# Layer-1 attention scores from one folded projection, with the key bias as a row term

### What is the reference?

```python
# x: (128, 32, 128), cond: (128, 128)
h = film(rmsnorm(x, norm1_w), cond, film1_w, film1_b)   # eps = 1e-6
Q = h @ q_w + q_b
K = h @ k_w + k_b
V = h @ v_w + v_b
scores = einsum('bnd,bmd->bnm', Q, K) * D ** (-0.5)
out = einsum('bnm,bmd->bnd', softmax(scores), V)
x = x + (out @ proj_w + proj_b)
```

### What was edited?

The scores no longer use separate Q and K. Once, at the start of phase 1, TensorE computes Wq times Wk transposed, a column Wq bk and a column Wk bq into `wqk`. Then Q K^T = (h Wqk + (Wk bq)^T) h^T + (h Wq bk) 1^T: one projection for a group instead of two, and one more set of small matmuls that starts each score sum with the key bias as a term that is constant along a row. As the scores read `h` itself, GpSimd's next writing of that buffer waits for them. The bias row goes onto the folded values (each softmax row sums to one), so that the update of phase 2 adds to `X` in place and GpSimd's `keep` goes. The mean square is scaled in ScalarE's squaring, and its epsilon is added by ScalarE instead of VectorE.

```diff
 # GpSimd, add_shift
                 elif phase == 2:
-                    pool.wait_ge(qkv1_ready, 3 * (g + 1))
+                    pool.wait_ge(s1_ready, g + 1)
...
 # GpSimd, attention1
-                keep(2, g, p)
...
 # VectorE, update
-                else:
-                    dve.wait_ge(xg_ready, gg + 1)
+                elif phase == 2:
+                    dve.wait_ge(x_updated, gg + 1)
+                    dve.tensor_tensor(X[:, x_group(g), :], by_tile(y_ps[:, :]), X[:, x_group(g), :],
+                                      ALU.add).then_inc(x_updated, 1)
+                else:
+                    dve.wait_ge(xg_ready, gg + 1 - NG)
                     dve.tensor_tensor(X[:, x_group(g), :], by_tile(y_ps[:, :]), by_tile(xg[:, p, :]),
                                       ALU.add).then_inc(x_updated, 1)
...
 # VectorE, move_v1, mean_square
-                dve.wait_ge(qkv1_ready, 3 * g + 3)
+                dve.wait_ge(qv1_ready, 2 * g + 2)
...
-                dve.tensor_copy(Vs[:, p, 0:GN], bank[4][:, :]).then_inc(v1_moved, 1)
-
-            def mean_square(gg, p):
-
-                dve.wait_ge(ssq_ready, gg - 2 * NG - 2)
-                wait(dve, rstd_ready, gg - 1)
-                dve.tensor_scalar(v_sb[:, p, :], ssq[:, p, :], 1.0 / D, 1e-6, ALU.mult, ALU.add).then_inc(v_ready, 1)
+                dve.tensor_tensor(by_tile(Vs[:, p, 0:GN]), by_tile(bank[4][:, :]), biases(2), ALU.add).then_inc(v1_moved, 1)
...
 # VectorE, mlp, phase 1, first step
                         update(0, 7, 1)
+                        dve.wait_ge(wqk_ready, 1)
+                        dve.tensor_copy(wqk[:, :], bank[6][:, 0:D + 2]).then_inc(wqk_copied, 1)
                         return
...
 # ScalarE, sum_squares, move_qk1
-                    act.wait_ge(v_ready, gg - 1)
                 for t in tiles:
-                    last = act.activation(squares[:, t, :], X[:, x_tile(gg, t), :], ACT.Square, accum_out=ssq[:, p, t:t + 1])
+                    last = act.activation(squares[:, t, :], X[:, x_tile(gg, t), :], ACT.Square, scale=D ** -0.5,
+                                          accum_out=ssq[:, p, t:t + 1])
                 if tiles[-1] == TG - 1:
                     last.then_inc(ssq_ready, 1)
-
-            def move_qk1(g, p, which):
-
-                act.wait_ge(qkv1_ready, 3 * g + which + 1)
-                if which == 0:
-                    act.activation(Qs[:, p, :], bank[2][:, :], ACT.Identity, bias=c("q1b")).then_inc(qk1_moved, 1)
-                else:
-                    act.activation(Ks[:, p, :], bank[3][:, :], ACT.Identity, bias=c("k1b")).then_inc(qk1_moved, 1)
+                    act.wait_ge(ssq_ready, gg - 2 * NG - 2)
+                    act.wait_ge(rstd_ready, gg - 1)
+                    act.activation(v_sb[:, p, :], ssq[:, p, :], ACT.Identity, bias=eps1[:, :]).then_inc(v_ready, 1)
+
+            def move_q1(g, p):
+
+                act.wait_ge(qv1_ready, 2 * g + 1)
+                act.activation(Qs[:, p, :], bank[2][:, :], ACT.Identity, bias=wqk[:, D + 1:D + 2]).then_inc(q1_moved, 1)
...
 # TensorE, qkv1, scores1, and the fold in the second step of phase 1
-                pe.matmul(bank[2][:, :], w("q1"), h[:, p, :], start=True, stop=True).then_inc(qkv1_ready, 1)
-                pe.matmul(bank[3][:, :], w("k1"), h[:, p, :], start=True, stop=True).then_inc(qkv1_ready, 1)
+                pe.matmul(bank[2][:, :], wqk[:, 0:D], h[:, p, :], start=True, stop=True).then_inc(qv1_ready, 1)
...
                 for t in range(TG):
-                    for b in range(TB):
-                        at = slice(P * t + L * b, P * t + L * (b + 1))
-                        last = pe.matmul(bank[7][L * b:L * (b + 1), L * t:L * (t + 1)], Qs[:, p, at], Ks[:, p, at],
-                                         start=True, stop=True)
+                    for n in range(2):
+                        for b in range(TB):
+                            at = slice(P * t + L * b, P * t + L * (b + 1))
+                            to = bank[7][L * b:L * (b + 1), L * t:L * (t + 1)]
+                            if n == 0:
+                                pe.matmul(to, h[:, p, at], wqk[:, D:D + 1].broadcast_to([D, L]), start=True, stop=False)
+                            else:
+                                last = pe.matmul(to, Qs[:, p, at], h[:, p, at], start=False, stop=True)
                 last.then_inc(s1_ready, 1)
...
+            def fold_qk():
+                pe.wait_ge(o_used, 2 * NG)
+                pe.matmul(bank[6][:, 0:D + 1], w("q1T"), w("k1T", 0, D + 1), start=True, stop=True)
+                pe.matmul(bank[6][:, D + 1:D + 2], w("k1T"), c("q1b"), start=True, stop=True).then_inc(wqk_ready, 1)
```

More of the change, by code:

```diff
@@ L42 @@
 W_NAMES = [("Wt", 6 * D), ("film1", 2 * D), ("film2", 2 * D), ("Wproj", D), ("v1", D), ("proj1", D),
-           ("Wqkv", 3 * D), ("W1_0", FF), ("W2_0", FF), ("q1", D), ("k1", D), ("W1_1", FF), ("W2_1", FF)]
+           ("Wqkv", 3 * D), ("W1_0", FF), ("W2_0", FF), ("q1T", D), ("k1T", D + 1), ("W1_1", FF), ("W2_1", FF)]
 W_AT, W_ALL = {}, 0
@@ L49 @@
 C_NAMES = [("bt", 6), ("g1", 1), ("be1", 1), ("g2", 1), ("be2", 1), ("bq", 1), ("bk", 1), ("bv", 1), ("b1_0", NC),
-           ("n1", 1), ("n2", 1), ("f1b", 2), ("f2b", 2), ("q1b", 1), ("k1b", 1), ("v1b", 1), ("b1_1", NC)]
+           ("n1", 1), ("n2", 1), ("f1b", 2), ("f2b", 2), ("q1b", 1), ("v1b", 1), ("b1_1", NC)]
 C_AT, C_ALL = {}, 0
@@ L102, in build @@
         ssq, squares = sb("ssq", [P, 2, TG]), sb("squares", [P, TG, D])
+        eps1 = sb("eps1", [P, 1])
+        wqk = sb("wqk", [D, D + 2])
         gT = Kx
@@ L118, in build @@
         fold_ready, fold_copied, rows_ready = sem("fold_ready"), sem("fold_copied"), sem("rows_ready")
+        wqk_ready, wqk_copied = sem("wqk_ready"), sem("wqk_copied")
         stats_done, mv_done, v_ready, rstd_ready = sem("stats_done"), sem("mv_done"), sem("v_ready"), sem("rstd_ready")
@@ L138, in build @@
         rden_ready, o_used, ot_ready, ot_moved = (sem(n) for n in ("rden_ready", "o_used", "ot_ready", "ot_moved"))
-        qkv1_ready, qk1_moved, v1_moved, s1_ready, max1_ready, s1_used, p1_ready, den1_ready, rden1_ready, p1_scaled, pt1_ready, ssq_ready = (
-            sem(n) for n in ("qkv1_ready", "qk1_moved", "v1_moved", "s1_ready", "max1_ready", "s1_used", "p1_ready", "den1_ready",
+        qv1_ready, q1_moved, v1_moved, s1_ready, max1_ready, s1_used, p1_ready, den1_ready, rden1_ready, p1_scaled, pt1_ready, ssq_ready = (
+            sem(n) for n in ("qv1_ready", "q1_moved", "v1_moved", "s1_ready", "max1_ready", "s1_used", "p1_ready", "den1_ready",
                              "rden1_ready", "p1_scaled", "pt1_ready", "ssq_ready"))
@@ L454, in _ @@
             dve.memset(mv[:, :, :], 1e-5)
+            dve.memset(eps1[:, :], 1e-6)
             link(dve.memset(Vs[:, :, :], 1.0))
@@ L719, in attention1 @@
                 move_v1(g, p)
-                mean_square(2 * NG + g + 3, 1 - p)
                 if first:
@@ L728, in _ @@
             group_steps(dve, mlp(3), turns=2)
-            dve.wait_ge(xg_ready, 4 * NG)
+            dve.wait_ge(xg_ready, 3 * NG)
             for half in range(2):
@@ L901, in attention1 @@
                 sum_squares(2 * NG + g + 3, 1 - p, (0, 1))
-                move_qk1(g, p, 0)
-                move_qk1(g, p, 1)
+                move_q1(g, p)
                 sum_squares(2 * NG + g + 3, 1 - p, (2, 3))
             group_steps(act, mlp(1))
+            act.wait_ge(wqk_copied, 1)
             group_steps(act, attention1, first=2)
@@ L1132, in down, with qv1 @@
                 last.then_inc(y_ready, 1)
-            def qkv1(g, p):
+            def qv1(g, p):
                 pe.wait_ge(h_ready, 2 * NG + g + 1)
-                wait(pe, qk1_moved, 2 * g)
-                pe.matmul(bank[2][:, :], w("q1"), h[:, p, :], start=True, stop=True).then_inc(qkv1_ready, 1)
-                pe.matmul(bank[3][:, :], w("k1"), h[:, p, :], start=True, stop=True).then_inc(qkv1_ready, 1)
+                wait(pe, q1_moved, g)
+                pe.matmul(bank[2][:, :], wqk[:, 0:D], h[:, p, :], start=True, stop=True).then_inc(qv1_ready, 1)
                 wait(pe, v1_moved, g)
@@ L1142, in qkv1 @@
                                      start=True, stop=True)
-                last.then_inc(qkv1_ready, 1)
+                last.then_inc(qv1_ready, 1)
             def scores1(g, p):
-                pe.wait_ge(qk1_moved, 2 * g + 2)
+                pe.wait_ge(q1_moved, g + 1)
                 wait(pe, s1_used, g)
                 for t in range(TG):
-                    for b in range(TB):
-                        at = slice(P * t + L * b, P * t + L * (b + 1))
-                        last = pe.matmul(bank[7][L * b:L * (b + 1), L * t:L * (t + 1)], Qs[:, p, at], Ks[:, p, at],
-                                         start=True, stop=True)
+                    for n in range(2):
[6 more added lines that the diff above has]
```

(10 more changed lines are left out.)

### Where does the old version spend its time?

One profiled execution on the slowest core, in us unless ns is written; L12 is line 12 of the kernel. 1 busy time (PEld: TensorE's weight loads), 2 busy tenths in 40 slices (PEclk: granted clock), 3 DMA queues, 4 the chain that ended last, 5 costly groups with the idle time before them and its releaser, 6 DMA issues.

```text
span 264.2 us, 9848 instructions
## 1 busy us (share of the span) xinstructions
PE 241.1 (91%) x3708; PEld 178.9 (68%) x3708; DVE 171.9 (65%) x515; ACT 150.4 (57%) x338; POOL 161.6 (61%) x169
## 2 busy tenths in 40 slices
PE   0588787997999998999999999999999899999995
PEld 0546475876877876677777778657665577777775
DVE  3869996888889988445554452898899445541002
ACT  2368565667668659855454557357467555444440
POOL 7452453864856958776666666899999555543110
PEclk9999999999999999999999999999999999999999
DMA  6965323323344453430000000000000011001112
GB/s 214 317 217 130 94 78 99 126 59 118 118 134 117 114 129 82 147 95 0 2 0 0 0 0 0 4 2 0 0 0 2 0 42 41 16 24 42 40 40 82
DMA packets 17451, 18.00 MB, mean 68 GB/s; under 512 B 2321, under 2 KB 13073, under 8 KB 17297
## 3 DMA queue, kind: packets, MB, share of 16 engines
q1 hardware_dynamic: 16848, 15.67, 20.2%
q10 hardware_dynamic: 576, 1.98, 2.2%
HBM read 11.48 MB, written 4.59 MB: 61 GB/s over the span
## 4 chain that ended last, share of the span: by engine, by line
PE 61%; DVE 9%; POOL 8%; issue 7%; ACT 5%; DMA 4%; SPq 4%; ACTq 1%; POOLq 0%; DVEq 0%
PE bank L1130 22%; PE bank L946 18%; PE bank L990 5%; PE bank L1020 4%; PE bank L922 4%; POOL h L332 2%; PE bank L1041 2%; PE bank L1002 2%; ACT xhat L757 2%; DMA X<-x 2%; DMA values_scratch<-Vs 2%; SPq L251 2%; POOL rstd L398 2%; PE bank L970 1%; ACT squares L885 1%
## 5 line engine op out<-in xcount | busy, mean ns | idle before, releaser
L757 ACT ACTIVATE xhat<-X,shift,rstd 128x128 f32 (+1 forms) x96 | 40.2, 485 | 50.3 <-POOL shift L321 50.3
L1130 PE MATMUL bank<-W,Kx 128*128 128x128 f32 x512 | 59.6, 275 | 0.0
L1130 PEld LDWEIGHTS bank<-W,Kx 128*128 128x128 f32 x512 | 58.5, 192 | 1.0 <-issue 1.0
L946 PE MATMUL bank<-h,W 128*128 128x512 f32 x124 | 56.5, 595 | 0.1
L332 POOL TENSOR_TENSOR h<-hA,B 128x512 f32<-128x512 f32 x32 | 34.1, 1065 | 27.3 <-DVE hA L492 27.0
L812 ACT ACTIVATE Kx<-bank,col 128x512 f32<-128x512 f32 x64 | 39.0, 676 | 8.6 <-PE bank L946 8.6
L492 DVE TENSOR_TENSOR hA<-bank,A 128x512 f32<-128x512 f32 x32 | 21.7, 678 | 31.5 <-PE bank L922 16.4
L946 PEld LDWEIGHTS bank<-h,W 128*128 128x128 f32 x124 | 22.2, 190 | 21.8 <-issue 21.8
L340 POOL TENSOR_TENSOR Ss<-Sc,smax 128x512 f32<-128x512 f32 x16 | 16.8, 1050 | 26.9 <-DVE smax L514 26.7
L319 POOL TENSOR_TENSOR rstd<-v_sb,minus_half 128x4 f32<-128x4 f32 x24 | 24.6, 1026 | 11.9 <-DVE v_sb L477 6.8
L922 PEld LDWEIGHTS bank<-ident,xhat 128*128 128x128 f32 x128 | 15.6, 144 | 14.5 <-issue 10.0
(11 more groups left out here) (118 smaller groups left out, 394.2 us busy)
## 6 DMA issues: line engine op xcount, KB each, us to landing
values_scratch<-Vs SPq DMA_DIRECT2D x8, 288.0 KB, 2.5
Vx<-values_scratch SPq DMA_DIRECT2D x32, 72.0 KB, 2.0
gate<-gates_scratch SPq DMA_DIRECT2D x32, 64.0 KB, 2.1
gate<-gates_scratch SPq DMA_DIRECT2D x16, 128.0 KB, 2.6
out<-X SPq DMA_DIRECT2D x7, 256.0 KB, 2.3
Kx<-Ks SPq DMA_DIRECT2D x24, 64.0 KB, 1.9
W<-weights ACTq DMA_DIRECT2D x1, 1152.0 KB, 5.6
X<-x SPq DMA_DIRECT2D x4, 256.0 KB, 7.0
```

The source lines that it names most:

```text
L757: last = act.activation(xhat[:, p, P * t:P * (t + 1)], X[:, x_tile(gg, t), :], ACT.Identity, bias=shift[:, p, t:t + 1], scale=rstd[:, p, t ...
L946: last = pe.matmul(bank[2 + n][:, :], w(f"W1_{phase // 2}", n), h[:, p, :], start=True, stop=True)
L1130: last = pe.matmul(y[t // 2][:, P * t:P * (t + 1)], gT[:, p, n, P * t:P * (t + 1)], w(f"W2_{phase // 2}", n), start=(n == 0), stop=(n == N ...
```

### How fast was the old version?

| | |
|---|---|
| time, median of 3 runs | 265.29 us (265.17 to 267.44) |
| profiled execution: its own time | 266.06 us |
| profiled execution: span | 264.2 us |
| TensorE matmul (PE) busy | 241.1 us, 91% |
| TensorE weight load (PEld) busy | 178.9 us, 68% |
| VectorE (DVE) busy | 171.9 us, 65% |
| GpSimd (POOL) busy | 161.6 us, 61% |
| ScalarE (ACT) busy | 150.4 us, 57% |
| granted TensorE clock | full in every slice |

### What was predicted before the run?

TensorE was to bound layer-1 attention at about 4.1 us a group, VectorE close behind: 4.9 us gained over eight groups, less 0.4 us for folding and 0.6 us for waits, about 4 us, giving 261.3 us (259.4 to 263.4).

### Did it help?

Change in run time: -1.1%.

| | before | after |
|---|---|---|
| time, median of 6 runs each | 265.81 us (265.17 to 267.44) | 262.7 us (261.72 to 264.97) |
| ratio, 95% interval | | 0.989 (0.9855 to 0.9925) |
| span of the profiled execution | 264.2 us | 261.3 us |
| TensorE matmul / VectorE / ScalarE / GpSimd busy, us | 241.1 / 171.9 / 150.4 / 161.6 | 237.8 / 168.8 / 148.8 / 151.2 |

The account below looks back on a forecast made before the run.

Parts of the forecast that it names:

- GpSimd's turn falls to 3.5 us: Layer-1 attention: taking the 1.23 us residual copy off GpSimd cuts its chain from 4.72 to 3.5 us a turn.
- TensorE goes from 4.66 to 4.1 us a group: Layer-1 attention: key projection goes (1.02 us a group), second score set comes (0.46 us); TensorE becomes the bound.
- the second set of small score matmuls costs as much as the first (0.46 us): Layer-1 attention scores on TensorE: the added set was assumed as long as the present one, 0.46 us a group.
- the rival's extra 0.5 us a group for two-step sums: Layer-1 scores: two-step sums stop matmul overlap; with later shifted-rows release, time stays about 265.5 us; within 1%: 0.19.
- 0.4 us for the folding matmuls: Saturated MLP stage before layer-1 attention: the folding matmuls there take 0.4 us off the gain.
- 0.6 us for waits that do not close up: Allowance taken off the 4.9 us gain of layer-1 attention for waits that remain: 0.6 us.
- the 4.9 us of the sum: Layer-1 attention: gain of 0.6 us a group, 4.9 us over eight groups, before the deductions.
- The mean square takes 0.69 us off VectorE: Layer-1 attention: moving the mean square off VectorE cuts its turn from 4.08 to 3.4 us, 0.69 us each.
- The shifted rows may stay longer, their next writer comes later anyway: Layer-1 attention: shifted rows must stay until the scores are done, but their next writer comes later than that anyway.

### Why was the prediction right, and which term was off?

The prediction was 261.3 us with a range of 259.4 to 263.4 us; the measured 262.7 us lies in its upper part. The direction and the mechanism were right; the gain, forecast at about 4 us, was 2.9 us.

**Main cause of the gain.** In layer-1 attention two limits stood almost level before: a chain round GpSimd, 4.72 us a group, and TensorE, 4.64 us. The change lowered both, and the turn fell to 4.42 us on average. With the residual copy put back alone, GpSimd was the bound again at about 4.56 us a group and the kernel took 264.68 us (ratio to before 0.9975, 0.994 to 1.001). With the two projections put back alone, TensorE was busy 10.00 us of 10 at 4.64 us a group, and the kernel took 264.85 us (0.9946). With the whole change it took 262.7 us (0.989). So one half without the other goes only the small step down to the next limit. It is not worth nothing: from the stage's first projection to the start of the next phase, in one execution of each, the whole change saved 3.4 us of 50.75, and 2.1 us stayed with the copy put back, 1.6 us with the projections.

**"GpSimd's turn falls to 3.5 us": right in kind.** It has no copy any more, its busy time in the stage fell from 9.22 to 7.05 us of 10, and it went from 8% of the chain that ended last to 1%. One thing the step left out: before the change the chain that ended last went round GpSimd from about 190 us on, but from 175 to 190 us it went through VectorE's mean square, product and softmax and ScalarE's squares, with the mean square held by the residual copy.

**"TensorE goes from 4.66 to 4.1 us a group": right, and half of the turns show it.** Every second turn took 4.14 us. When VectorE's hindrance was taken away, all the steady turns took 4.08 to 4.14 us with TensorE busy 10.00 us of 10. The guess that the second set of small score matmuls costs as much as the first (0.46 us) was a little high: from the scores' start to the weighted values it was 0.38 us before and 0.76 us in a turn without waiting after. So the second set cost no more than the first, and the rival's extra 0.5 us a group for two-step sums did not come.

**"0.4 us for the folding matmuls": nearly right.** They moved everything behind them by 0.53 us.

**"0.6 us for waits that do not close up": the term that was mis-sized.** It was about 2.3 us. Every second turn took 4.69 us, because VectorE's scaling of the softmax rows, two operands in SBUF, took 0.84 to 0.91 us instead of 0.29 us: it started while GpSimd worked and ended 0.14 to 0.15 us after GpSimd's operation. TensorE's program waits for the transpose of its result before the next scores, and TensorE stood still there for 0.55 to 0.61 us in each long turn. The scores themselves do not read it: only the weighted values behind them do. Whether the same wait, placed behind the 0.76 us of scores, would have cost nothing was not tried. With the exponentials written to PSUM, so that the scaling reads one wide operand from there, it took 0.29 us in all eight groups, each time wholly inside a GpSimd operation, and the kernel took 260.84 us (0.9802, 0.9759 to 0.9845). The difference of the ratios, 0.0088 of 266 us, is 2.3 us; from the first projection to the next phase it was 47.38 - 45.11 = 2.27 us. Without that wait the forecast gain would have been exceeded (5.2 us against 4). That the time stayed in the range is thus partly luck: the stretch without the wait shrank by 50.75 - 45.11 = 5.64 us, 0.7 us more than the 4.9 us of the sum, 0.52 us of it at the entry to the next phase, which the sum did not count.

**"The mean square takes 0.69 us off VectorE": a wait taken for work.** Put back on VectorE in the changed kernel, the same 4-column operation took 0.15 to 0.17 us in seven of eight groups. Before, in six of eight groups it started under GpSimd's residual copy and ended with it: one began at 175.22 us and took 1.23 us, until 176.45 us, and the copy ran from 175.15 to 176.42 us.

```profile
175.15 1.27 POOL L348 TENSOR_TENSOR xg<-X,row 128x512 f32<-128x512 f32 x1
175.22 1.23 DVE L590 TENSOR_SCALAR v_sb<-ssq 128x4 f32<-128x4 f32 x1
```

So the change took the place out of VectorE's row where the two engines used to collide, and with GpSimd's operations now at other times the collision came back a few steps earlier in that row, at the scaling; only the transpose stands between it and the point for which TensorE waits. Before the change the scaling was slow only in the first two groups (1.25 and 1.03 us) and took 0.29 to 0.37 us afterwards.

The Trainium skill, in "SBUF — State Buffer", section "Who interferes with whom", says that "A DVE instruction with two SBUF inputs contends with a GpSimd instruction that reads SBUF", and that a VectorE instruction with at most one SBUF input, outside its two-port modes, does not. By that rule, the traces agree on the scaling: 0.78 to 1.25 us against 0.29 us with two SBUF inputs, always 0.29 us with the wide one in PSUM. The mean square is another case: it reads one operand from SBUF and was held all the same. What holds it was not tried.

**"The shifted rows may stay longer, their next writer comes later anyway": right.** In this stage GpSimd never stood idle before the shifted rows, so the later release cost nothing.

What stays open: why the turns alternate rather than settle. The start of GpSimd's operations against VectorE's changes by turns (GpSimd waits 1.67 us for the mean square in one turn and 0.83 us in the next), but what sets that rhythm was not tried. What the mean square's move to ScalarE is worth alone is open too: put back, it cost 1.1 us by the ratios, which the intervals do not make certain, and 0.4 us in the stage.

### What carries over to other kernels?

Where two engines' chains are nearly level in a stage, lowering one gains only the step down to the other: here 4.72 and 4.64 us a group, and with either half of the change taken back 0.3 to 0.5% of gain was left of 1.1% (the smaller not clear of noise). Before taking a VectorE operation's mean time as work, look at its shortest instance: 0.15 us of work showed as 0.69 us because GpSimd was running. When GpSimd's schedule moves, look for the VectorE operation with two SBUF operands that now falls under it; moving one wide operand to PSUM cost two idle banks and no time, and was worth 2.3 us here.

### What was not expected of the hardware?

A VectorE operation on 4 columns took up to 1.23 us, because it waited for the whole of a GpSimd operation on 512 columns; alone it took 0.15 us. For the scaling, where one operand is a broadcast of 4 columns, the broadcast from SBUF beside a wide SBUF operand was enough for a wait of 0.49 to 0.96 us (0.78 to 1.25 us against 0.29 us), and a wide PSUM operand beside the same broadcast had none. Not every operation on SBUF waits: in the kernel before, the transpose of the softmax rows, one operand from SBUF to SBUF, took 0.31 us at 183.90 us, inside a GpSimd operation (183.59 to 184.69 us), as it did where GpSimd was idle. The exponentials cost ScalarE nothing more when written to PSUM (0.28 us against 0.31 us), nor the scaling when read from there (0.29 us).
